# Preparing the second layer's first batch inside the first layer's last gap

### What does this kernel compute?

```python
# layer one: softmax within each chunk of 256 neighbours, summed over the chunks
scores = clip(q @ k.T / 8, -10, 10); scores = where(adj == 0, -10, scores)
ctx = sum over chunks of softmax(scores in the chunk) @ v in the chunk
x = x + layernorm(ctx @ Wo.T + bo + h) * gamma + beta       # h = relu(layernorm(x))
# layer two: graph attention with four heads
h = relu(layernorm(x)); Wh = h @ W
e = leaky_relu(ei[:, None] + ej[None, :], 0.2)              # ei = Wh . a1, ej = Wh . a2
x = x + elu(softmax(where(adj > 0, e, -9e15)) @ Wh)
```

### What was edited?

Both layers now share a set of buffers and semaphores (`Between`). Layer one's gap between its last two batches is 8 groups longer. In it, batch 0 of layer two is loaded, normalized, transposed and projected to `Wh`; the edge terms, the exchange of the maximum and the exponentials follow during layer one's last batch, and the mask is turned to one bit there in eight pieces, after each query tile has used it. The weight columns are made at the start of layer one. Layer two starts at slot -17. For its other batches ScalarE copies `Wh` from PSUM alone, two blocks at a time, and VectorE is given the norm four slots before the transpose.

```diff
+GAPX = 8
+NORM1_AT, TURN1_AT, WH1_AT = (6, 10, 14, 18), (18, 19, 23, 27), (19, 23, 27, 31)
+RS1_AT, EJ1_AT, EIT1_AT, CEN1_AT, EXP1_AT, XQV1_AT = (6, 7, 8, 9), 22, 35, 38, 40, 41
+WALL_AT = 2
+ONE_BIT_AT = (1, 9)
-H_AT1, TR_AT1, HT_AT1, WH_AT1, COPY_AT1 = 1, 3, 5, (7, 11), (9, 13)
+H_AT1, TR_AT1, HT_AT1, WH_AT1, COPY_AT1 = -1, 3, 5, (7, 11), (9, 13)
...
# layer one
+        def gap(b):
+            return GAPG + (GAPX if b == nb - 2 else 0)
         def groups_of(b):
-            return range(GROUPS + GAPG if b + 1 < nb else TAILG)
+            return range(GROUPS + gap(b) if b + 1 < nb else TAILG)
...
# SyncE
+                    if t == T - 2 and b + 2 == nb:
+                        for i in range(2):
+                            sp.wait_ge(x1_out[i], T // 2 * 16)
+                        for u in range(T):
+                            sp.wait_ge(tr_done, (nb - 1) * T + u + 1)
+                            if u >= 2:
+                                sp.wait_ge(h1_done, u - 1)
+                            sp.dma_start(xin[:, u], tile_of(x1_v, 0, u)).then_inc(x1_in[u % 2], 16)
...
# VectorE
+            def one_bit_masks(k):
+                for half, at in enumerate(ONE_BIT_AT):
+                    t = tile_at(k, at if k < GROUPS else ONE_BIT_AT[0])
+                    if t is not None:
+                        rows, words = slice(BLK // 2 * half, BLK // 2 * (half + 1)), slice(t * TW // 4, (t + 1) * TW // 4)
+                        dve.wait_ge(edge_done, 1)
+                        dve.tensor_tensor(adj_w[:, rows, words], adj_w[:, rows, words],
+                                          edge_w[:, :, None].to_broadcast([P, BLK // 2, TW // 4]), ALU.bitwise_and)
...
                         for v in (2 * (k - GROUPS), 2 * (k - GROUPS) + 1):
                             prepare(b + 1, v)
+                            if b + 2 == nb:
+                                second_layer(v)
+                    else:
+                        second_layer_terms(k)
+                        one_bit_masks(k)
+                    if b == 0 and k == WALL_AT:
+                        weights()
+                        dve.memset(edge[:, :], EDGE).then_inc(edge_done, 1)
...
# TensorE, in second_layer(v): Wh in psS by pairs of blocks, and
+                    if v == TURN1_AT[t]:
+                        pe.wait_ge(h1_done, t + 1)
...
+                                ins = pe.transpose((psN, psD)[c][:, j * P:(j + 1) * P], xin[:, t, j, c * P:(c + 1) * P], ident[:, :])
...
# layer two
-        FIRST, LAST = PREP_FROM - SLOTS, nb * SLOTS + 24
+        FIRST, LAST = MULT_W[0] - SLOTS - 1, nb * SLOTS + 24
...
+            for b, s in preparing(g):
+                first, step = (-2, 10) if b == 1 else (LN0, LN_STEP)
...
-                        act.activation(wh[:, b % 2, TB * t + 2 * i].rearrange("p h e -> p (h e)"),
-                                       psP[:, 0, 0:H * W1], ACT.Copy).then_inc(wh_done[0], 1)
+                        act.activation(whs[b % 2][:, TB * t + 2 * i:TB * t + 2 * i + 2].rearrange("p k h e -> p k (h e)"),
+                                       psP[:, :, 0:H * W1], ACT.Copy).then_inc(wh_done[0], 1)
...
-                        dve.tensor_copy(wh[:, b % 2, TB * t + 2 * i + 1].rearrange("p h e -> p (h e)"),
-                                        psP[:, 1, 0:H * W1]).then_inc(wh_done[1], 1)
```

More of the change, by code:

```diff
@@ L118, in linker @@
     return link
-def layer0(nc, mask, x, adjT, wqT, wkT, wvT, woT, bq, bk, bv, bo, gamma, beta, x1, nb):
+W1 = D + 2
+XW = D + 1
+PARTS = 3
+KC = 4
+KCH = BLK // KC
+TT = 2
+TH = T // TT
+SW = TT * TW
+SU = H * TH
+U = SU * TT
+SLOTS = U * KCH
+RING = 2 * KCH
+BANKS = 6
+ALPHA = 0.2
+SHIFT = 60.0
+EDGE = 0x40
+SIGN_LEAD = 10
+MASK_LEAD = 8
+LN0, LN_STEP = -8, 12
+H_AT1, TR_AT1, HT_AT1, WH_AT1, COPY_AT1 = -1, 3, 5, (7, 11), (9, 13)
+RS_W = 41
+EJ_W = 42
+EIT_W, EIC_W = 43, 44
+CEN_W, EXP_W, XQV_W = 46, 47, 48
@@ new lines, with __init__, sb, sem @@
+MULT_W = (48, 1, 14, 30)
+HI_W = (51, 3, 18, 34)
+REST_W = (52, 4, 19, 35)
+MID_W = (54, 6, 21, 37)
+LO_W = (55, 7, 22, 38)
+ELU_W = tuple(SLOTS - 6 + KCH * t for t in range(T))
+PREP_FROM = -20
+GAPX = 8
[3 more added lines that the diff above has]
+ONE_BIT_AT = (1, 9)
+class Between:
+    def __init__(self, nc, ctx, nb):
+        def sb(name, shape, dt=F32):
+            return ctx.enter_context(nc.sbuf_tensor(name, shape, dt))
+        def sem(name):
+            return ctx.enter_context(nc.semaphore(name))
+        self.mask = sb("mask", [P, BLK, N], I8)
+        self.ident = sb("ident", [P, P])
+        self.w_all = sb("w_all", [P, FH, H, W1])
+        self.wh0 = sb("wh0", [P, BLK, H, W1])
+        self.ejb = sb("ejb", [P, 2, BLK, H])
+        self.xq = sb("xq", [P, 2, BLK, H])
+        self.xqv = sb("xqv", [P, 2, BLK, H])
+        self.cq = sb("cq", [P, 2, 2, BLK, H])
+        self.ei_d = nc.dram_tensor("ei_between", [nb, H, N], F32).ap()
+        self.mx_d = nc.dram_tensor("max_between", [nb, P * H], F32).ap()
+        self.x_in = [sem(f"x1_in{i}") for i in range(2)]
+        self.h_done = sem("h1_done")
+        self.tr_done = sem("tr1_done")
+        self.hT_done = sem("hT1_done")
+        self.wh_proj = sem("wh_proj")
+        self.wh_done = [sem(f"wh_done{i}") for i in range(2)]
+        self.ei_done = sem("ei_done")
+        self.mxp_done = sem("mxp_done")
+        self.mx_out = sem("mx_out")
+        self.mx_in = sem("mx_in")
+        self.eiT_done = sem("eiT_done")
+        self.eis_done = sem("eis_done")
+        self.ei_out = sem("ei_out")
+        self.d_done = sem("d_done")
+        self.q_done = sem("q1_done")
+        self.xqv_done = sem("xqv_done")
@@ L123, in layer0 @@
+def layer0(nc, two, x, adjT, wqT, wkT, wvT, woT, bq, bk, bv, bo, gamma, beta, w, a1, a2, x1, nb):
     with ExitStack() as ctx:
@@ L131, in sem @@
             return ctx.enter_context(nc.semaphore(name))
+        mask, ident, w_all, wh, ejb, xq, xqv, cq = (two.mask, two.ident, two.w_all, two.wh0, two.ejb, two.xq, two.xqv, two.cq)
         w_s = sb("w_s", [P, 3 * FH, F])
@@ L163, in layer0 @@
         hy = sb("hy", [P, 2, TB, F])
[L164 to L168, removed]
+        edge = sb("edge", [P, 4], I8)
+        spare = cq[:, 1].rearrange("p i k h -> p (i k h)")
+        mv1 = spare[:, 0:2 * BLK].rearrange("p (k i) -> p k i", i=2)
+        rs1, tmp1, var1 = (spare[:, i * BLK:(i + 1) * BLK] for i in (2, 3, 4))
+        st2 = spare[:, 80:104].rearrange("p (j i) -> p j i", j=TB)
+        mv2 = spare[:, 104:112].rearrange("p (j i) -> p j i", j=TB)
+        rs2, nmr2, tmp2, var2 = (spare[:, i:i + TB] for i in (112, 116, 120, 124))
+        eis = hT[:, 1, 0, 0:BLK * H].rearrange("p (k h) -> p k h", h=H)
+        mx_p, mx, cen = (hT[:, 1, 1, i * H:(i + 1) * H] for i in (8, 9, 10))
+        mxB, eiT = hT[:, 0, 0, :], hT[0:BLK * H, 0, 1, 0:P]
+        adj_w, edge_w = mask[:, :, :].bitcast(I32), edge[:, :].bitcast(I32)
+        a_rows = r_f[:, :].rearrange("p (i h d) -> p i h d", i=2, h=H)
+        wa = ctxT[:, 1, 0:F].rearrange("p (h d) -> p h d", h=H)
         psS = ps("psS", [P, 2, 2, TW])
@@ L279, in alive @@
         def alive(b, k):
-            return [(b, k)] + ([(b - 1, k + GROUPS + GAPG)] if b and k + GROUPS + GAPG < TAILG else [])
+            before = k + GROUPS + gap(b - 1)
+            return [(b, k)] + ([(b - 1, before)] if b and before < TAILG else [])
+        def gap(b):
+            return GAPG + (GAPX if b == nb - 2 else 0)
         def groups_of(b):
-            return range(GROUPS + GAPG if b + 1 < nb else TAILG)
+            return range(GROUPS + gap(b) if b + 1 < nb else TAILG)
         def turned(t):
@@ L328, in store, with exchange_max, store_ei @@
                 sp.dma_start(tile_of(x1_v, b, t), hy[:, n % 2]).then_inc(x1_out[n % 2], 16)
+            def exchange_max():
+                sp.wait_ge(mxp_done, 1)
+                sp.dma_start(two.mx_d[0].rearrange("(p h) -> p h", h=H), mx_p[:, :]).then_inc(mx_out, 16)
+                sp.wait_ge(mx_out, 16)
+                sp.dma_start(mxB, two.mx_d[0].partition_broadcast(P)).then_inc(mx_in, 16)
+            def store_ei():
+                sp.wait_ge(eis_done, 1)
+                for kb in range(BLK):
+                    sp.dma_start(two.ei_d[0, :, kb * P:(kb + 1) * P], eiT[kb * H:(kb + 1) * H, :]).then_inc(ei_out, 16)
             load_x(0, 0)
@@ L340, in _ @@
             load_adjacency()
+            for c in range(FH):
+                sp.dma_start(w_all[:, c, :, 0:D], w[c * P:(c + 1) * P, :, :]).then_inc(w_in, 16)
+            sp.dma_start(a_rows[:, 0], a1.partition_broadcast(P)).then_inc(w_in, 16)
+            sp.dma_start(a_rows[:, 1], a2.partition_broadcast(P)).then_inc(w_in, 16)
             for m in range((T - 1) * STRIPS):
@@ L352, in _ @@
                             load_x(b + 2, u)
+                    if t == T - 2 and b + 2 == nb:
[6 more added lines that the diff above has]
+                            sp.dma_start(xin[:, u], tile_of(x1_v, 0, u)).then_inc(x1_in[u % 2], 16)
```

(157 more changed lines are left out.)

80 lines of the change are left out of this document (39 added, 41 removed).

### What did one profiled run look like?

The page is one execution under the profiler, slowest core; times in us unless marked ns, Lnnn a source line. Parts: engine busy times, 40 slices in busy tenths (PEclk is TensorE's granted clock), DMA queues, the critical chain, the costliest instruction groups (busy, mean ns, idle before and its releaser), DMA issues. The chain is left out here.

```text
span 4520.6 us, 83340 instructions
## 1 busy us (share of the span) xinstructions
PE 4328.3 (96%) x34312; PEld 2531.1 (56%) x34312; DVE 3414.3 (76%) x4242; ACT 2977.7 (66%) x3498; POOL 3109.9 (69%) x2262
## 2 busy tenths in 40 slices
PE   7999999999999999999999999399999999999997
PEld 3334334334334334333333333299999999999997
DVE  4875875776776776776687677388888988889885
ACT  3664664664665665566566466188888888878885
POOL 4685685675675676676577477367787868778785
PEclk9999999999999999999999999699999999999999
DMA  6001001001001000000000000111120212212111
GB/s 200 10 10 38 10 10 30 19 10 29 20 10 29 20 10 28 20 8 27 15 10 20 10 10 20 54 34 55 48 83 27 76 33 71 67 38 81 32 57 43
DMA packets 126973, 160.82 MB, mean 36 GB/s; under 512 B 8833, under 2 KB 109185, under 8 KB 126593
## 3 DMA queue, kind: packets, MB, share of 16 engines
q1 hardware_dynamic: 126592, 155.49, 11.0%
HBM read 121.64 MB, written 33.83 MB: 34 GB/s over the span
## 5 line engine op out<-in xcount | busy, mean ns | idle before, releaser
L585 ACT ACTIVATE e_sb<-e_sb 128x1024 f32<-128x1024 f32 x1024 | 1081.2, 1057 | 898.2 <-DVE e_sb L687 861.2
L687 DVE SCALAR_TENSOR_TENSOR e_sb<-psS,mask 128x1024 f32<-128x1024 f32 x1024 | 1202.7, 1216 | 436.5 <-PE psS L816 435.9
L1426 PE MATMUL psA<-xy,ring_p 128*128 128x195 bf16 x8192 | 1398.1, 248 | 9.7 <-DVE red L1303 9.7
L1426 PE MATMUL psA<-xy,ring_s 128*128 128x195 bf16 x8192 | 1397.8, 248 | 0.0
L418 POOL TENSOR_TENSOR e_sum<-e_sb 128x1024 f32<-128x1024 f32 x384 | 918.5, 2392 | 463.1 <-ACT e_sb L585 331.5
L1222 ACT ACTIVATE ring_s<-eiB,ejb 128x1024 int8<-128x1024 f32 x1024 | 1088.5, 1135 | 9.9 <-PE psA L1426 9.9
L816 PE MATMUL psS<-qT,kT 64*128 64x512 f32 x4096 | 1020.0, 616 | 4.6 <-DVE e_sb L687 4.5
L829 PE MATMUL psN<-e_sb,v_sb 128*32 128x512 f32 x8192 | 985.2, 598 | 12.5 <-ACT num L523 12.5
L1426 PEld LDWEIGHTS psA<-xy,ring_p 128*128 128x128 fp8e4 x8192 | 799.3, 98 | 13.7 <-DVE red L1303 11.5
L1426 PEld LDWEIGHTS psA<-xy,ring_s 128*128 128x128 fp8e4 x8192 | 798.4, 97 | 7.9
L816 PEld LDWEIGHTS psS<-qT,kT 64*128 64x128 f32 x4096 | 351.7, 186 | 642.4 <-issue 404.8
(11 more groups left out here) (117 smaller groups left out, 4246.9 us busy)
## 6 DMA issues: line engine op xcount, KB each, us to landing
eiB<-ei_between SPq DMA_DIRECT2D x64, 512.0 KB, 4.3
xin<-x SPq DMA_DIRECT2D x32, 512.0 KB, 3.8
xr<-x SPq DMA_DIRECT2D x32, 512.0 KB, 4.8
x_between<-hy SPq DMA_DIRECT2D x32, 512.0 KB, 3.2
xin<-x_between SPq DMA_DIRECT2D x32, 512.0 KB, 5.6
xo<-x_between SPq DMA_DIRECT2D x32, 512.0 KB, 4.3
out<-o_sb SPq DMA_DIRECT2D x32, 512.0 KB, 5.2
xr<-adjT SPq DMA_DIRECT2D x24, 512.0 KB, 4.2
```

The lines of the kernel that those rows point to most:

```text
L585: act.activation(e_sb[:, n % ES], e_sb[:, n % ES], ACT.Exp, scale=SCALE).then_inc(exp_done, 1)
L687: dve.scalar_tensor_tensor(out=e_sb[:, n % ES], in0=psS[:, s % 2], scalar=-CLIP_RAW, in1=mask[:, kb, cols][:, None, :].to_broadcast([P, 2, ...
L1426: ins = pe.matmul(psA[:, i % BANKS, br * PARTS * XW:(br + 1) * PARTS * XW], part[:, n % RING, k, tt * TW + j * P:tt * TW + (j + 1) * P], x ...
```

### What were the times without the change?

| what | value |
|---|---|
| time, median of 3 | 4523.58 us (4523.34 to 4524.16) |
| the profiled execution | 4522.35 us, span 4520.6 us |
| TensorE (PE) busy | 4328.3 us, 96% |
| VectorE (DVE) busy | 3414.3 us, 76% |
| ScalarE (ACT) busy | 2977.7 us, 66% |
| GpSimd (POOL) busy | 3109.9 us, 69% |
| last instruction of layer one, first of layer two | POOL ends at 2856.64 us; POOL and SyncE begin at 2860.06 us |
| first matmul of layer two's main loop | 2950.69 us |

### What did the forecast say?

TensorE bounds both layers but not the seam between them; 64 + 3 + 12 - 28 - 5 - 4 = 42 us less gives 4481 us, 4464 to 4502 in 8 of 10 cases, faster by over 0.2% with 0.94.

### Faster or slower?

The kernel needs nearly the same time, 0.39% less.

The changed kernel takes 4506.82 us (median of 6 runs) against 4523.46 us for the kernel before (6 runs): a ratio of 0.9961, with a 95% interval of 0.9951 to 0.9971. It is about 17 us faster, where 42 us were forecast.

What follows compares the result with a forecast made beforehand.

Steps and rivals of the forecast that it cites:

- The seam: Between layers one and two: 64.60 us only preparing layer two's first batch; starting layer two earlier takes about 64 us off.
- the longer gap: Layer one's gap: four tiles' transposes and projections on TensorE, 20.4 us, with waits and norms about 28 us added.
- the weight columns: At the start of layer one: making them costs about 4 us.
- the 15 us that the prediction had put there: Layer one's last batch: VectorE's new work, mask 8.99 us plus some 6 us of edge terms; paid fully only in the slower case (0.03).
- the charge of 5 us: Layer one's last batch: mask and edge terms on VectorE hit a loop with TensorE busy 296.01 of 297.80 us; 5 us added.
- an earlier norm and no VectorE copies should take most of: Inside layer two: most of TensorE's 18.4 us of waits at the first transposes of six batches goes, counted as 12 us.
- the 15 us of the forecast: Layer two: 12 us from TensorE's waits at transposes, 3 us from no longer preparing batch 1's tile before its first slot.
- the 26.4 us before the first main matmul, less 3 us: Start of layer two: ScalarE (23.33 us busy) paces this stretch, so it stays, except 3 us for batch 1's tile.

### Why was the prediction right in its direction and wrong in its size?

**What the change was worth, and where it went.** Preparing layer two's first batch inside layer one took 34.4 us off the point at which layer two begins its own work (GpSimd's first product of `Wh`, from 2924.6 to 2890.2 us in the traces). From there on layer two took 20 us more than before, and 17 us were left. The main cause of the loss is the slot in which VectorE was given layer two's norms: two of the four stood there ahead of a reduction that TensorE waits for, stretched by GpSimd's work from 1.14 to 5.4 us. With the norms issued just one slot later, everything else as changed, the kernel took 4473.2 us and not 4506.8.

**The seam: right.** The prediction took 64 us off the path and charged 28 us for the longer gap, 5 for the mask and edge terms in layer one's last batch and 4 for the weight columns: 27 us net. Measured: 61.5 us off, 23.7 us for the gap, nothing for the last batch, 3.8 us at the start: 34.4 net by the traces. The forecast had charged the gap with TensorE's own 20.4 us of transposes and projections and 8 us of waits. The 8 us did not come, because TensorE ran nearly without waits there (3.4 us of waits in 106 us around it). The 23.7 us also hold 3.8 us of output projections that came into the gap from the last batch, so the new work itself cost 19.9 us. In the last batch VectorE got 14.8 us more work, close to the 15 us that the prediction had put there, and TensorE's waits for VectorE to take the scores grew from 0.6 to 3.0 us; the batch did not get longer because the projections had left it. That the charge of 5 us came out as nothing is in part luck: the prediction did not count on the projections.

**The step that failed: "an earlier norm and no VectorE copies should take most of" the old wait of TensorE for layer two's transposes, counted as 12 us gained.** The old wait did go: slot 7 of layer two's batches 1 to 6, where it stood, became 21.5 us shorter. (The prediction placed it at a batch's first transposes; it was at those of the second tile.) But the earlier norm was put in slots 55, 3, 15 and 27, each time in front of the reduction that frees TensorE's accumulators. Slots 16, 17 and 56 became 31.2 us longer over the same batches, and TensorE's waits for the reductions grew from 9.7 to 40.1 us. Removing a wait was counted; what the moved work would now stand in front of was put at nothing. The copies of `Wh`, named in the same step, had no part in the loss: with VectorE copying half of them again the kernel took 4505.8 us. With the norm two slots later, where it was before, it took 4490.2 us with the old wait back; with it one slot later, right behind a reduction, 4473.2 us with neither wait. There layer two takes 15.1 us less than before from its first product to its last slot. That this is the 15 us of the forecast (12 for the waits and 3 at the start) is chance: the first 56 slots lost 4.9 us, and the batches behind them gained 20.

**Why so short a norm could do it.** The subtractions of a norm last 1.14 us alone and 5.4 us in slots 15 and 55, where GpSimd works beside them, its piece of the mask (2.40 us, once in eight slots) among that work. In slots 3 and 27, where they last 3.2 and 1.1 us, the norm stands ahead of a reduction too, and no wait followed. The old wait was of the same kind: the subtractions of slot 5 lasted 7.3 us beside GpSimd's work and held the transposes of slot 7. With the mask piece issued one slot later, and the norm unmoved, the subtractions took 1.8 us in slot 15 and 3.3 us in slot 55. The wait at slot 16 disappeared and that at slot 56 stayed, but VectorE also came to the first 2.7 us sooner and to the second 2.0 us later against TensorE, so that run shows the cause of the stretch and not how much of each wait is due to it. It was slower as a whole (4555.4 us), since TensorE then waited 42.7 us for the piece itself.

**The start of layer two: the second step that was off.** The prediction kept the 26.4 us before the first main matmul, less 3 us, because ScalarE paced them. The first matmul came after 14.2 us, 11.9 us sooner, yet slot 56 of the first batch came 3.5 us later than before, counted from that first product. The first part was misread: what held the first matmul was the tile of batch 1, whose copy stood behind ten of ScalarE's signs and whose projection stood in front of the first matmul, and without the tile 11.9 us went and not 3. But what ScalarE does pace, the pieces of the mask, did not come faster: ScalarE had started 18 signs at the first matmul before and 7 after, and one unbroken row of 22 signs, 22.86 us, then holds the chain of waits. With half of the signs left out for the first four pieces, slot 56 came 4.8 us sooner. The signs are not all of it. Of the 14.6 us that the first ten slots grew, 7.9 are waits of TensorE, 1.8 the tile's projection that fell into them, and about 4.9 are left by difference. Half of these are in slot 0, which took 5.18 us at a granted clock of 0.50 and not 2.71 at 1.00 as before; no run tests the clock by itself. In this term the forecast was off by 6 to 7 us.

**The sum.** Layer two was put at 15 us less and took 20 us more, a miss of 35 us: 6.5 up to slot 56 of the first batch and 28.5 behind it, where 12 us were to be gained and 16.5 were lost. The seam gave 7 us more than forecast. Together that is the 28 us by which the profiled run missed the forecast.

### What carries over to other kernels?

Issuing work earlier on an in-order engine takes it out of one wait and puts it in front of something else: before moving it, look up which instruction now stands behind it and who waits for that. One slot made 33.6 us here. And where two engines slow each other, the length to reckon with is the longest in the rows of that place, not that of the quiet ones.

### What did the runs show of the hardware?

VectorE's fp32 subtraction from SBUF to SBUF, four instructions of 128x256, took 1.14 us with GpSimd idle and 5.4 us beside GpSimd's work (7.3 us in one slot of the kernel before), and the profile counts all of it as busy VectorE. The Trainium skill says on its page "SBUF — State Buffer", in the section "Who interferes with whom", that such a `tensor_scalar` can take a pair of ports which VectorE shares with GpSimd, and that the one that issues second is blocked for the other's whole instruction. The traces agree: in slot 55 the last subtraction ends about 0.15 us after GpSimd's piece does (3486.90 and 3486.75 us), and moving that piece by a slot shortened the four in slot 15 from 5.4 to 1.8 us. Back to back, each of the four can lose to another GpSimd instruction: in slot 55 they took 0.35, 2.18, 0.70 and 2.45 us beside GpSimd instructions of 2.23, 0.65 and 2.40 us.

TensorE's clock was granted at 0.50, the lower of its two levels, from 2890.2 to 2904.4 us, after an end of layer one in which TensorE was busy 17.38 of 51.30 us, and 0.83 in the 27 us after that. The first slot ran at 0.50 and took 5.18 us. In the kernel before, TensorE had transposed and projected a tile ahead of its first slot (busy 5.40 us of the last 26.1), the clock was granted at 1.00 from the first slot on, and that slot took 2.71 us.
